# Two cross-attention layers: block maxima turned by VectorE, low input tiles made a step group ahead

**Trace summary.** One profiled execution on the slowest core, in us unless ns is written; L12 is line 12 of the kernel. 1 busy time (PEld: TensorE's weight loads), 2 busy tenths in 40 slices (PEclk: granted clock), 3 DMA queues, 4 the chain that ended last, 5 costly groups with the idle time before them and its releaser, 6 DMA issues.

```text
span 1106.9 us, 17548 instructions
## 1 busy us (share of the span) xinstructions
PE 1060.2 (96%) x4960; PEld 866.1 (78%) x4960; DVE 932.7 (84%) x1470; ACT 727.8 (66%) x1260; POOL 713.7 (64%) x566
## 2 busy tenths in 40 slices
PE   6999899999999999999999999999999999999998
PEld 6889878787878887788877787787878787787867
DVE  8767789988898888889997898888898888889874
ACT  5556567766666766667766776666666666666661
POOL 2012457777676867668676767677676767667673
PEclk9999999999999999999999999999999999999999
DMA  7966556452646454354747554352537444352443
GB/s 282 331 199 210 156 156 174 113 161 79 172 107 188 139 145 119 102 163 114 215 106 210 152 167 126 99 155 79 175 100 200 120 136 129 91 164 77 139 127 97
DMA packets 101614, 165.36 MB, mean 149 GB/s; under 512 B 34192, under 2 KB 40464, under 8 KB 100368
## 3 DMA queue, kind: packets, MB, share of 16 engines
q1 hardware_dynamic: 101120, 164.19, 51.6%
q10 hardware_dynamic: 336, 0.02, 0.0%
q0 software_dynamic: 64, 0.03, 0.0%
HBM read 103.83 MB, written 26.28 MB: 118 GB/s over the span
## 4 chain that ended last, share of the span: by engine, by line
PE 86%; DVE 5%; issue 3%; POOL 3%; DMA 1%; ACT 1%; SPq 1%; DVEq 0%; POOLq 0%
PE bank L631 29%; PE bank L556 28%; PE bank L615 9%; PE bank L580 5%; PE bank L593 5%; DVE x_lo L946 3%; PE bank L687 2%; PE bank L672 2%; PE bank L669 2%; PE bank L695 2%; POOL p_lo L1160 1%; PE bank L603 1%; DVE o_f L1059 1%; DMA o_f<-Wk 1%; POOL o_f L1137 0%
## 5 line engine op out<-in xcount | busy, mean ns | idle before, releaser
L1160 POOL TENSOR_TENSOR p_lo<-probs,p_hi 128x512 fp32r<-128x512 f32 x256 | 334.5, 1328 | 139.1 <-ACT p_hi L837 139.1
L752 ACT CAST qa<-bank 64x512 fp32r<-64x512 f32 x256 | 148.8, 581 | 276.0 <-PE bank L556 271.1
L1137 POOL TENSOR_TENSOR o_f<-o_f,bc 128x512 f32<-128x512 f32 x128 | 166.2, 1298 | 191.5 <-DMA bc<-rows_d 191.5
L961 DVE TRANSPOSE_TENSOR_REDUCE mred<-bank 128x16 f32<-128x512 f32 x256 | 167.8, 693 | 67.3 <-PE bank L580 67.1
L631 PE MATMUL bank<-o_hi,wo_hi 128*128 128x512 f32 x512 | 210.3, 411 | 1.7 <-DVE res L1067 0.9
L631 PE MATMUL bank<-o_lo,wo_hi 128*128 128x512 f32 x512 | 200.3, 391 | 0.0
L631 PE MATMUL bank<-o_hi,wo_lo 128*128 128x512 f32 x512 | 200.1, 391 | 0.0
L953 DVE TENSOR_TENSOR qb<-bank,qa 64x512 fp32r<-64x512 f32 x256 | 171.3, 669 | 8.3 <-ACT qa L752 4.3
L1059 DVE TENSOR_TENSOR o_f<-bank,o_f 64x512 f32<-64x512 f32 x256 | 169.6, 663 | 5.3 <-ACT o_f L844 1.4
L1144 POOL TENSOR_TENSOR o_lo<-o_f,o_hi 128x512 fp32r<-128x512 f32 x124 | 165.5, 1334 | 11.1 <-ACT o_hi L855 7.3
L1045 DVE TRANSPOSE_TENSOR_REDUCE dsum<-probs 128x16 f32<-128x512 f32 x256 | 162.6, 668 | 0.3 <-ACT probs L830 0.3
(11 more groups left out here) (132 smaller groups left out, 1533.2 us busy)
## 6 DMA issues: line engine op xcount, KB each, us to landing
bc<-rows_d SPq DMA_DIRECT2D x128, 256.0 KB
qa<-qa SPq DMA_DIRECT2D x128, 128.0 KB, 2.3
qb<-qa SPq DMA_DIRECT2D x128, 128.0 KB, 2.5
x_f<-x_d SPq DMA_DIRECT2D x36, 256.0 KB, 4.3
x_f<-xT SPq DMA_DIRECT2D x32, 256.0 KB, 4.1
res<-xT SPq DMA_DIRECT2D x32, 256.0 KB, 4.4
x_d<-res SPq DMA_DIRECT2D x32, 256.0 KB, 4.3
res<-x_d SPq DMA_DIRECT2D x28, 256.0 KB, 4.3
```

Source lines behind the costliest of these rows:

```text
L752: nc.scalar.copy(qa[0:D, buf, h, :], q_bank(k)[h * D:(h + 1) * D, :]).then_inc(qhi_done, 1)
L961: nc.vector.tensor_reduce(mred[:, buf, 16 * h:16 * h + 16], lg_ps[buf][h][:, :].rearrange("p (b q) -> p b q", q=32), AX_X, ALU.max, apply_ ...
L1137: nc.gpsimd.tensor_tensor(o_f[:, k % OBUF, :], o_f[:, k % OBUF, :], bc[:, k % BBUF, :], ALU.mult).then_inc(on_done, 1)
L1160: nc.gpsimd.tensor_tensor(p_lo[:, h, :], probs[:, h, :], p_hi[:, h, :], ALU.subtract).then_inc(plo_done, 1)
```

**Starting point.**

- median of 3 runs: 1108.73 us (1108.54 to 1111.23)
- the profiled execution: its time, its span: 1108.72 us, 1106.9 us
- TensorE clock granted, mean: 0.998 of full
- TensorE busy: 1060.2 us, 96%
- VectorE busy: 932.7 us, 84%
- ScalarE busy: 727.8 us, 66%
- GpSimd busy: 713.7 us, 64%
- share of TensorE in the chain that ended last: 86%; the turning of maxima (L603) 1%
- a 256 KB input tile from `x1_d`, issue to landing: 4.3 us (median)

**Task.**

```python
def layer(x, ctx, mask_A, mask_B, Wq, Wk, Wv, Wo, bo, tok_A, tok_B):
    q, k, v = x @ Wq, ctx @ Wk, ctx @ Wv            # split into 16 heads of 64
    logits = einsum('bhqd,bhkd->bhqk', q, k) * 64 ** -0.5
    col_bias = zeros((2048, 128))
    col_bias = col_bias.at[:, tok_A].set((-20 * (1 - mask_A))[:, None])
    col_bias = col_bias.at[:, tok_B].set((-20 * (1 - mask_B))[:, None])
    probs = softmax(logits + col_bias, axis=-1)
    out = einsum('bhqk,bhkd->bhqd', probs, v)       # heads joined again
    return out @ Wo + bo + x
```

**Modification.** The matmul `turn_maxima` goes. `full_max` now turns the maxima with four 32x32 VectorE transposes, each from another group of 32 partitions into partitions 0 to 31 of an SBUF tile `mt`, and then reduces `mt`; it stands ahead of `q_lo` in VectorE's order. For chunks 2 to 15 the low input parts are made in the first four steps of the chunk before, one tile in a step: ScalarE writes the high part to a scratch tile `x_t`, VectorE replaces it by the low rest, and a DMA stores it to `xlo_d` in memory. In the sixth step, once the last query projection of the chunk is through, one DMA of 1 MB loads all four into `x_lo`. The high parts are still made where they were. `split_x(1)` of VectorE now makes four tiles. `dsum` and the transposed maxima have one buffer; the stores of four groups at the start move to ScalarE's queue; input tiles are loaded earlier, and residual tiles one step later.

```diff
+    xlo_d = nc.dram_tensor("xlo_d", (XT, P, Q), F32, kind="Internal").ap()
...
-        tok = sb("tok", [P, 3 * T], F32)
-        dsum = sb("dsum", [P, 2, P], F32)
+        x_t = sb("x_t", [P, Q], F32)
+        dsum = sb("dsum", [P, P], F32)
...
+        mt = ident[0:32, :].rearrange("r (b q) -> r b q", q=32)
...
         def low_x(eng, c, t):
-            if c == 0:
-                eng.wait_ge(x_lo_done, t + 1)
-            elif t < 3:
-                eng.wait_ge(x_lo_done, XT + 3 * (c - 1) + t + 1)
+            if c < 2:
+                eng.wait_ge(x_lo_done, XT * c + t + 1)
             else:
-                eng.wait_ge(x_lo2_done, c)
+                eng.wait_ge(x_lo_in, 16 * (c - 1))
+
+        def early_x(k):
+            c, t = k // PAIRS + 1, k % PAIRS
+            return (c, t) if 2 <= c < TOTAL and t < XT else None
...
# SyncE
+            def store_low(c, t):
+                n = XT * (c - 2) + t
+                sp.wait_ge(xt_lo_done, n + 1)
+                if c > 2:
+                    sp.wait_ge(x_lo_in, 16 * (c - 2))
+                sp.dma_start(xlo_d[t, :, :], x_t[:, :]).then_inc(xt_out, 16)
+
+            def load_low(c):
+                sp.wait_ge(q_done, PAIRS * c)
+                sp.wait_ge(xt_out, 16 * XT * (c - 1))
+                sp.dma_start(x_lo[:, :, :].bitcast(F32), xlo_d[:, :, :].rearrange("t p q -> p t q")).then_inc(x_lo_in, 16)
+
             for k in STEPS:
                 if k + 1 < GROUPS:
                     load_group(k + 1)
+                if k > PAIRS and k % PAIRS == 5 and k // PAIRS < TOTAL - 1:
+                    load_low(k // PAIRS + 1)
                 if ok(k + 2):
                     dup_q(k + 2)
                 if ok(k + 1):
...
+                if c == 0 and s < XT:
+                    load_x(1, s)
+                if early_x(k + 2):
+                    load_x(*early_x(k + 2))
                 if k >= 0 and c < TOTAL - 1:
-                    if s < XT:
-                        load_x(c + 1, s)
...
-                if PAIRS <= k < LAST and s < XT:
-                    load_res(c - 1, s)
+                if PAIRS <= k < LAST and 0 < s <= XT:
+                    load_res(c - 1, s - 1)
...
+                if early_x(k):
+                    store_low(*early_x(k))
...
# TensorE
-            def turn_maxima(k):
-                if k == 0:
-                    pe.wait_ge(qhi_done, 2)
-                    pe.wait_ge(qlo_done, 2)
-
-                need(pe, p_done, 2 * (k - 1) + 1)
-                pe.wait_ge(mred_done, 2 * k + 2)
-                pe.transpose(turn_bank(k)[0:32, 0:P], mred[:, k % 2, :], ident[:, :]).then_inc(mt_done, 1)
...
-                if ok(k + 1):
-                    turn_maxima(k + 1)
...
# ScalarE
+            def early_high(c, t):
+                n = XT * (c - 2) + t
+                if n == 0:
+                    act.wait_ge(ext_out, 16 * LAYERS)
+                need(act, xt_out, 16 * n)
+                act.wait_ge(x_in[t], 16 * (c + 1))
+                nc.scalar.copy(x_t[:, :].bitcast(F32R), x_f[:, t, :]).then_inc(xt_hi_done, 1)
...
# VectorE
             def split_x(c):
-                for t in range(3 if c else XT):
+                for t in range(XT):
...
             def full_max(k):
                 buf = k % 2
-                dve.wait_ge(mt_done, k + 1)
+                dve.wait_ge(mred_done, 2 * k + 2)
+                need(dve, mrow_done, k)
+                for b in range(NB):
+                    nc.vector.transpose(mt[:, b, :], mred[32 * b:32 * b + 32, buf, :]).then_inc(mt_done, 1)
+                dve.wait_ge(mt_done, 4 * k + 4)
                 need(dve, mrow_in[buf], 16 * (k // 2))
-                nc.vector.tensor_reduce(mrow[:, buf, :], turn_bank(k)[0:32, 0:P].rearrange("r (b q) -> r q b", q=32),
-                                        AX_X, ALU.max, negate=True).then_inc(mrow_done, 1)
+                nc.vector.tensor_reduce(mrow[:, buf, :], mt.rearrange("r b q -> r q b"), AX_X, ALU.max, negate=True)\
+                  .then_inc(mrow_done, 1)
...
+            def early_low(c, t):
+                dve.wait_ge(xt_hi_done, XT * (c - 2) + t + 1)
+                nc.vector.tensor_tensor(x_t[:, :].bitcast(F32R), x_f[:, t, :], x_t[:, :].bitcast(F32R), ALU.subtract)\
+                  .then_inc(xt_lo_done, 1)
...
             for k in STEPS:
                 if ok(k + 1):
                     block_max(k + 1)
+                    full_max(k + 1)
                 if ok(k + 2):
                     q_lo(k + 2)
-                if ok(k + 1):
-                    full_max(k + 1)
-                if k >= 0 and k % PAIRS == 5 and k // PAIRS < TOTAL - 1:
-                    split_x(k // PAIRS + 1)
+                if k == 5:
+                    split_x(1)
...
+                if early_x(k):
+                    early_low(*early_x(k))
...
# GpSimd
-                high_x(pool, c, 3)
-                nc.gpsimd.tensor_tensor(x_lo[:, 3, :], x_f[:, 3, :], x_hi[:, 3, :], ALU.subtract).then_inc(x_lo2_done, 1)
```

More of the change, by code:

```diff
@@ L117, in two_cross_attentions @@
         ints = bc[:, 2, :].bitcast(I32)
+        tok = x_t
         ext = tok[:, T:T + LAYERS * T].rearrange("p (l t) -> p l t", l=LAYERS)
@@ L120, in two_cross_attentions @@
         m_f = w_st[0:MR, 0, 0, :]
-        m_hi, m_lo = (dsum[0:MR, i, :].bitcast(F32R) for i in range(2))
+        m_hi, m_lo = (p_hi[0:MR, i, 0:P] for i in range(2))
         g_f = res[:, :, :].rearrange("p a b -> p (a b)")
@@ L168, in two_cross_attentions @@
         x_hi2_done = sem("x_hi2_done")
-        x_lo2_done = sem("x_lo2_done")
+        xt_hi_done = sem("xt_hi_done")
+        xt_lo_done = sem("xt_lo_done")
+        xt_out = sem("xt_out")
+        x_lo_in = sem("x_lo_in")
         sup_in = [sem(f"sup_in{i}") for i in range(2)]
@@ L255, in q_bank @@
             return out_ps if k == 1 else q_ps
-        def turn_bank(k):
-            return q_ps if k == 0 else lg_ps[(k + 1) % 2][0]
         def sum_bank(n):
@@ L318, in load_x @@
                 if c:
-                    low_x(sp, c - 1, t)
+                    high_x(sp, c - 1, t)
+                    if c <= 2:
+                        low_x(sp, c - 1, t)
+                    else:
+                        sp.wait_ge(xt_lo_done, XT * (c - 3) + t + 1)
                 src, col = x_source(c)
@@ L369, in load_res @@
                 if c == TOTAL - 1:
-                    low_x(sp, TOTAL - 1, 2)
-                    low_x(sp, TOTAL - 1, 3)
+                    high_x(sp, c, t)
+                    sp.wait_ge(xt_lo_done, XT * (c - 2) + t + 1)
                 else:
@@ L421, in store_group @@
             def store_group(g):
[L422 to L432, removed]
+                sp.wait_ge(g_kept, g + 1)
+                for to, part in ((kh_d, g_out[0]), (kl_d, g_out[1])):
+                    sp.dma_start(to[1, :, :, 2 * g:2 * g + 2, :].rearrange("p b m t -> p b (m t)"),
+                                 part.rearrange("p (b n) -> p b n", b=B)).then_inc(k1_out, 16)
             sp.wait_ge(ext_out, 16 * LAYERS)
@@ L501, in _ @@
                     sp.dma_start(v_d[1, :, :], v_s.rearrange("t h s d -> t (h s d)").bitcast(F32)).then_inc(v_out, 16)
-                if 0 < k <= GROUPS:
+                if 0 < k <= 4:
                     store_group(k - 1)
@@ L543, in project_q @@
                     pe.wait_ge(w_lo_done, TILES.index((None, XT - 1)) + 1)
-                if k == 2:
-                    pe.wait_ge(mrow_done, 1)
                 before = k - 1 if k > 2 else k - 2
@@ L572, in logits_a @@
                 need(pe, p_done, 2 * (k - 2) + 2)
-                need(pe, mrow_done, k)
                 if k > 2 and (k - 2) % 4 == 0:
@@ L622, in denominators @@
                 pe.wait_ge(p_done, 2 * (4 * n + 4 if 4 * n + 4 < LAST else LAST - 2) + 1)
-                pe.matmul(sum_bank(n), dsum[:, n % 2, :], comb[:, :], start=True, stop=True).then_inc(sum_done, 1)
+                pe.matmul(sum_bank(n), dsum[:, :], comb[:, :], start=True, stop=True).then_inc(sum_done, 1)
             def project_out(u, kks):
@@ L706, in _ @@
                     logits_a(0)
-                if w == KTL + 6:
-                    turn_maxima(0)
             project_q(2)
@@ L855, in o_high, with store_group @@
                 nc.scalar.copy(o_hi[:, i, :], o_f[:, k % OBUF, :]).then_inc(oh_done, 1)
+            def store_group(g):
+                cols = slice(512 * (g - 4), 512 * (g - 3))
+                act.wait_ge(g_kept, g + 1)
+                act.dma_start(v_d[B:2 * B, :, cols].rearrange("b t n -> t b n"),
+                              g_v[g % 2].rearrange("t b h s d -> t b (h s d)").bitcast(F32)).then_inc(v1_out[g % 2], 16)
+            def early_high(c, t):
[5 more added lines that the diff above has]
+                nc.scalar.copy(x_t[:, :].bitcast(F32R), x_f[:, t, :]).then_inc(xt_hi_done, 1)
             def slice_high(n):
@@ L877, in _ @@
                     keep_v(1)
+                if 4 < k <= GROUPS:
+                    store_group(k - 1)
```

(9 more changed lines are left out.)

**Estimate beforehand.** The prediction took TensorE to bound the middle of the kernel, closely followed by VectorE. It summed -25 + 30 + 10 us to a little slower and gave 1117 us, range 1088 to 1142 us.

**Outcome.** Slower: a run takes 4.0% more time than it did.

The changed kernel takes 1154.54 us (median of 4 runs, 1149.73 to 1156.66) against 1108.92 us in the same session: 1.0404 times as long, 95% interval 1.0355 to 1.0454. It is slower by about 46 us. The profiled execution has a span of 1151.2 us.

The account below looks back on a forecast made before the run.

Parts of the forecast that it names:

- the price of the transposes: VectorE's 512 small transposes: 0.12 to 0.19 us each, overlapped, 60 to 97 us in all, from a 193 ns 128x32 operation.
- Its 8 us for a step with a low tile: VectorE's need in the four of eight steps that also make a low tile: about 8 us.
- The sum: Whole kernel: -25 us of gain, +30 us of TensorE waits, +10 us for the load, a little slower.
- The step of 7.53 us that it started from: Middle of the kernel before: 55.8 steps of 7.53 us, TensorE busy 7.35 us and VectorE 6.60 us in each.
- The waits at the query bank: TensorE waits because q_lo frees the only query bank later: about 0.6 us in 56 steps, 30 us.
- The low tiles in four steps: VectorE's low tiles grow from 49 to 64, 19 us more at 1269 ns, falling into four of eight steps.
- The gain: TensorE loses 128 turns, some 11 us of chain, and 11.7 us of x_lo waits: 11 to 25 us if nothing else binds.
- The 1 MB load: Sixth step: 3.7 us or more, holding up query copies and the row of maxima, 0.5 to 1.5 us in 14 chunks, about 10 us.
- The other side: Strongest case for faster: transposes overlap down to 0.06 us, VectorE keeps up, 1092 us; faster overall had chance 0.37.

**Why the prediction was wrong: the turn cost VectorE 136 us and left no room for its uneven work.**

The prediction was 1117 us, slower; the direction was right and the size was not: 1154.5 us, outside its range.

**The main cause.** Turning the block maxima on VectorE costs it 1.06 us more in each of 128 steps, 136 us in all (1.27 us for four 32x32 transposes and a reduction, against 0.21 us for the reduction from PSUM). It had 125 us of idle time in front of these operations in the whole run; in a step of the trace the turn takes 1.06 of 1.21 us. In the kernel before VectorE hid its uneven work, the low input tiles, in that idle time; now this work delays TensorE. With the turn alone moved to VectorE the kernel took 1151.1 us against 1107.7 us, the whole loss; with the turn alone put back on TensorE the changed kernel took 1111.6 us. With three of the four transposes left out, and the turn otherwise where it was, the kernel with the turn alone fell to 1088.8 us: it is the length of the transposes. The place of the turn adds to it: with all four transposes, but behind the operation that makes the low part of a query (q_lo), the kernel with the turn alone took 1127.0 us.

**The step that failed: the price of the transposes.** The prediction took 0.12 to 0.19 us each, overlapped, 60 to 97 us in all, from a 128x32 operation of 193 ns. The transposes take 200 ns and do not overlap: four stand at a distance of 0.23 us, 102.6 us busy plus 16.4 us of gaps, and the reduction behind them takes 379 ns instead of 279 ns. The estimate missed about 40 to 75 us of VectorE's work. Of the 67.3 and 57.7 us that VectorE had idle before the block maxima and before the reduction, 29.7 us were left before the block maxima, 16.4 us as short gaps between the transposes, and 4.4 us before the reduction. From 140 to 560 us of the span the changed kernel makes 52 steps of 8.07 us, in which VectorE is busy 7.56 us (393.2 / 52); the prediction had 7.2 to 7.5 us. Its 8 us for a step with a low tile were right: 7.9 us.

**The sum.** Its terms were -25 us of gain, +30 us of waits at the query bank and +10 us for the load. They give 1124 us and not 1117 us, and 0.6 us in 56 steps are 34 us and not 30 us. The whole gain was taken off although the prediction itself allowed for it only if nothing else binds, and then let VectorE bind: with the turn alone on VectorE none of the eight intervals between TensorE's query projections in a chunk became shorter. (The step of 7.53 us that it started from left out the splitting of weights in that stretch; the starts of the query projections give 7.60 us.)

**The waits at the query bank.** Predicted as 30 us, because q_lo, which frees the one PSUM bank of the query projection, comes later in the step and VectorE lags in the four steps with a low tile. The mechanism was right: TensorE waited 44.0 us there, 53 times, and the four steps grew from about 7.5 to 8.2 us. But taking this wait away did not shorten the changed kernel: with q_lo put first again it took 1157.9 us. Where the low tiles were made as before, the same order was worth 24 to 27 us (1151.1 against 1127.0 us, in two sessions). In a trace of the changed kernel with q_lo first, of an execution 14 us longer than the median, the seven other steps of a chunk gained 2.7 us together and the sixth, in which the low tiles are loaded, lost 4.4 us: the row of maxima came later, SyncE waited for it, and each 1 MB load that stood behind it in the queue was issued 2.2 us later.

**The low tiles in four steps.** Priced from 1.27 us each, 19 us more of VectorE; they took 0.97 us mean, 0.68 us when undisturbed, so that all low tiles together took 61.7 us, 2 us more than before. Without these subtractions the changed kernel took 1119.0 us, 36 us less for 54.5 us of work left out, and TensorE's wait at the query bank fell from 44.0 to 9.3 us. The two savings, 43 us by the turn and 36 us by the tiles, are not added up: either one ends most of the waits at the query bank (1.6 us and 9.3 us were left of 44.0 us).

**The gain.** The prediction gave up to 25 us: 11 us of turns on TensorE and 11.7 us of waits for the low input tiles, rounded up. The first is there only where VectorE keeps up: with one transpose instead of four, the steps outside the sixth are 0.08 us shorter in the mean and 0.12 us in three of seven positions, 9 to 15 us in the whole run. The second was not: 11.7 us of waits for VectorE's low tiles became 13.3 us of waits for the DMA that loads them. This fits the low tiles made ahead winning nothing by themselves: with them alone the kernel is 0.55% slower (1111.6 us).

**The 1 MB load.** About 10 us were predicted, from 3.7 us for a load. TensorE waited 13.3 us for it, but a load took 6.5 us (median), and where VectorE was relieved of the subtractions TensorE waited 19.9 us: in the changed kernel a part of this wait is covered by the others. That the size came out near was in part luck.

**The other side.** The prediction's strongest case for a faster kernel was that the transposes overlap down to 0.06 us each and VectorE keeps up, 1092 us. One transpose of 0.23 us instead of four gave 1088.8 us with the low tiles made as before: so much VectorE does keep up with, but the condition did not hold.

**What to carry to other kernels.**

When an engine at 84% takes over work of the bound one, subtract the new work from the idle time that stands in front of it in each step, not from the mean: once that is used up, the uneven operations that used to hide there are paid by the other engine. And do not take off the time that the bound engine saves if the same sum lets another engine bind. Price a small instruction by its own kind and by the distance at which its copies follow each other; four short operations at 0.23 us each in every step were 119 us here. Moving a result through memory to make it early only moved the wait here (11.7 us for VectorE, 13.3 us for the DMA), since the load could not start before the old tiles were read.

**What the runs showed of the hardware.**

**VectorE and GpSimd get in each other's way.** The same operation on `x_t` (a subtraction with both inputs in SBUF) took 1.78 us at 429.38 and 0.68 us at 438.38 (the timeline of VectorE in the changed kernel). GpSimd then:

```profile
429.33 1.29 POOL L1171 TENSOR_TENSOR o_f<-o_f,bc 128x512 f32<-128x512 f32 x1 [2.36 <-DMA bc<-rows_d]
...
438.66 1.55 POOL L1171 TENSOR_TENSOR o_f<-o_f,bc 128x512 f32<-128x512 f32 x1 [2.69 <-DMA bc<-rows_d]
```

In the first case GpSimd had begun 0.05 us earlier, and VectorE ended 0.54 us after it (431.16 against 430.62), 0.14 us less than the length of its operation undisturbed; in the second VectorE had begun first, and GpSimd's operation grew from 1.29 to 1.55 us. So the one that began second lost nearly all of the time that the first still needed. The Trainium skill says of this, in "SBUF — State Buffer", section "Who interferes with whom", that a VectorE instruction with two SBUF inputs contends with a GpSimd instruction that reads SBUF, and that the order of issue decides which of the two is blocked; these rows agree.

**The clock after a long wait.** In the changed kernel TensorE waited 3.39 us for one of the 1 MB loads, up to 395.33. Windows with the granted clock as the third number from the end:

```profile
389.90:393.90 4.00, 2.05 (x9) 1.38 (x8) 3.21 (x5) 1.73 (x3) 3.31 (x3) 1.00 0.80 243
393.90:395.90 2.00, 0.57 (x1) 0.50 (x2) 0.00 (x0) 0.00 (x0) 1.14 (x1) 0.81 0.05 17
395.90:397.90 2.00, 2.00 (x6) 1.58 (x5) 0.00 (x0) 0.46 (x1) 0.14 (x1) 0.50 0.00 0
397.90:399.90 2.00, 2.00 (x9) 1.56 (x9) 1.86 (x5) 1.81 (x5) 0.00 (x0) 0.84 0.07 16
399.90:402.00 2.10, 2.10 (x11) 1.75 (x10) 2.00 (x6) 2.05 (x4) 1.37 (x2) 1.00 0.49 111
```

The clock had begun to fall from 2.4 to 1.2 GHz in the window in which the wait ended (0.81), stood at 0.50 in the next and at 1.00 from 399.90 on; the four matmuls behind the wait took 2.07 us where others of the line take 1.07 us. Around the waits of 1.0 to 1.2 us for `x_lo` in the kernel with the turn alone the clock was 1.00. Over the whole run it is a small part: the mean clock is 0.993 against 0.998, which by an estimate is 1151.2 x 0.007 - 1106.9 x 0.002, about 6 us.
